# Setup of a graph-network kernel: two comparisons of 3125 columns on VectorE in place of GpSimd, step tables summed part by part over seven banks, banks cleared ahead of step counts

## The chip, the cores and the metric

The kernel runs on one core of one Trainium2 chip. The time is the device time of one execution in microseconds (us), and the number quoted is the median of several runs. A core has five engines with queues of their own: TensorE (PE in the profile; its weight loads are PEld), VectorE (DVE), ScalarE (ACT), GpSimd (POOL) and SyncE (SP), which issues transfers. They meet only at semaphores. SBUF is the on-chip memory, PSUM holds the results of matmuls in eight banks.

## The reference, cut to what matters

Four graph layers run one after the other over 3125 nodes of 96 features and 53125 edges, which are sorted by destination:

```python
x = x + L0_gnn(relu(layernorm(x)), edges)             # three graph convolutions
x = x + L1_gnn(relu(layernorm(x)), edges, edge_attr)  # messages per edge, summed at dst
x = x + L2_gnn(relu(layernorm(x)), edges)             # attention over the edges of a dst
x = x + L3_gnn(relu(layernorm(x)), edges)             # mean of the neighbours
```

`segment_sum(h[src], dst)` stands in all of them. The kernel turns it into matmuls with a matrix of counts: how many edges go from node s to node d. That matrix is built once, at the start, and the change lies in what is computed ahead of it, from `src` and `dst` alone.

## The kernel before

**The stages.** Setup (0 to 59 us), the window loop that builds the matrix of counts (59 to 315 us), the three convolutions (to about 620 us), and then the other layers. All engines follow orders written out by hand; nothing is scheduled by a planner.

**The window loop.** The edges form T = 425 tiles of 125 edges, and the destinations NWIN = 157 windows of 20 nodes. A step is one tile in one window; there are S = 588. For each step VectorE makes two one-hot matrices (L666 and L667: an index row compared with a key per edge) and TensorE multiplies them into one of six PSUM banks (L1246). ScalarE moves a finished bank to `counts_T` and clears it (L1629, L1594). VectorE may be 15 steps ahead of TensorE (HOTS). While the loop runs, ScalarE also takes moments of X, the input, between windows (L1599), and GpSimd fetches rows of `dst`.

**The setup**, in which the keys of all steps are made:

- GpSimd writes index rows (iota) and identity matrices, and zeroes the first right one-hot (`onehotR[0]`, semaphore hots_zero). Then it compares an index row of 3125 int16 columns, which lies in X for the time being, with the last destination of each of the 125 runs of edges: L498 (>=) and L499 (>). TensorE sums the results over the lanes (L1212, 50 matmuls of one column). SyncE loads X only after that (L369, wait for runs_below_sum), since the index row lies there, and GpSimd writes its next index row (L501) after the same semaphore.
- VectorE works on rows of 425 numbers on one lane (L593 to L609) and reports step_rows. TensorE turns three of these rows into columns (L1206), while VectorE computes on `src` and `dst` as 85 lanes by 625 (L593 to L621). L593 and L594 are the two halves of a helper, `floor_div`, and so stand in several places.
- Five times (RC = 5 parts of 85 tiles, index c) VectorE makes the part's columns of `tq` (L625) and the rows of `sel` (L626, L627).
- TensorE sums over the five parts (L1221): eight tables of 125 lanes by 294 columns, one to a PSUM bank, each the sum of five matmuls. The matmul of part c reads only `tq[:, :, c, :]` and `sel[:, c, :]`. Bank 7 holds the sums of L1212 before that, which VectorE reads at L634, so the last table waits for run_rows_known (L637).
- VectorE makes the keys from the eight tables (L644 to L647, twice), and reports step_tables_used. ScalarE then counts with two Sign operations (L1612), TensorE turns the counts into rows (L1227, into bank 7) and clears the six banks of the window loop with matmuls by zeros (L1231). VectorE meanwhile makes a table of bank numbers (L649 to L654), takes the counts (L658), and starts the window loop when the six banks are clear (slot_free).

In this helper `link`, VectorE waits for each of its own results before it goes on:

```python
def link(ins):
    chain[0] += 1
    ins.then_inc(dve_chain, 1)
    dve.wait_ge(dve_chain, chain[0])
```

Of the kernel before, what the change touches and what calls it, by code (L numbers as in the profile page):

```python
# [17 lines left out]
ALU = mybir.AluOpType  # L18
# [4 lines left out]
N, E, D, DE = 3125, 53125, 96, 4  # L23
P = 125
# [7 lines left out]
BANKS = 6  # L32
# [3 lines left out]
RC, RR = 5, T // 5  # L36
# [30 lines left out]
def build_program(nc, x, dst_tiles, src_tiles, dst_lanes, dst_runs, src_runs, src_last_steps, edge_attr_T, weights_T,  # L67
# [3 lines left out]
    with ctx:  # L71
# [6 lines left out]
        def carver(region):  # L78
# [3 lines left out]
            def take(lanes, words):  # L82
# [48 lines left out]
        cols = take(RR, 3 * RC).rearrange("p (r c) -> p r c", r=3)  # L131
# [3 lines left out]
        sel = take(RR, RC * S // 2).bitcast(fp16).rearrange("p (c s) -> p c s", c=RC)  # L135
        sel_a = take(RR, S // 2).bitcast(fp16)
        tq = take(RR, 4 * RC * P // 2 ).bitcast(fp16).rearrange("p (q c i) -> p q c i", q=4, c=RC)
# [8 lines left out]
        iota_s = take(P, S // 2).bitcast(i16)  # L146
        below_words = take(P, 3126)
        below = below_words.bitcast(bf16).rearrange("p (q n) -> p q n", q=2)
        run_ring = take(P, 2 * T).bitcast(i32).rearrange("p (r t) -> p r t", r=2)
        node_edge, counted = take(P, 2 * B), take(P, 2 * B)  # L150
        run_last = take(P, 1).bitcast(i32)
# [7 lines left out]
        onehotR = [words[:, r * (B * W // 2):(r + 1) * (B * W // 2)].bitcast(fp16)  # L159
                   for words, n in ((hotsR, 8), (below_words, HOTS - 8)) for r in range(n)]  # L160
# [3 lines left out]
        iota_n = X[:, :, :].rearrange("p b c -> p (b c)").bitcast(i16)[:, 0:3126]  # L164
# [70 lines left out]
        PS = ctx.enter_context(nc.psum_tensor("PS", [128, 4096], fp32))  # L235
# [11 lines left out]
        slots = [PS[0:P, 512 * k:512 * k + B * W] for k in range(BANKS)]  # L247
# [79 lines left out]
        def before(it, c, end=NCH):  # L327
            return not isinstance(it, int) or 4 * it + c < end

        ld_edges, ld_rows, ld_w, ld_x, ld_p = sem("ld_edges"), sem("ld_rows"), sem("ld_w"), sem("ld_x"), sem("ld_p")  # L330
# [4 lines left out]
        step_rows, step_cols, tile_tables, step_tables, step_tables_used = (  # L335
            sem("step_rows"), sem("step_cols"), sem("tile_tables"), sem("step_tables"), sem("step_tables_used"))
        runs_below, runs_below_sum, run_rows_known, runs_counted = (
            sem("runs_below"), sem("runs_below_sum"), sem("run_rows_known"), sem("runs_counted"))
        run_rows_here = [sem(f"run_rows_here{k}") for k in range(2)]
        upto_cols, win_tables, win_iota, hots_zero = sem("upto_cols"), sem("win_tables"), sem("win_iota"), sem("hots_zero")  # L340
# [142 lines left out]
        def _(pool):  # L483
# [10 lines left out]
            pool.wait_ge(pool_consts, 7)  # L494
            pool.tensor_copy(identb[:, :], ident[:, :]).then_inc(pool_consts, 1)
            pool.memset(onehotR[0], 0.0).then_inc(hots_zero, 1)
            pool.wait_ge(ld_edges, 48)
            pool.tensor_scalar(below[:, 0, 0:N], iota_n[:, 0:N], run_last, None, ALU.is_ge).then_inc(runs_below, 1)  # L498
            pool.tensor_scalar(below[:, 1, 0:N], iota_n[:, 0:N], run_last, None, ALU.is_gt).then_inc(runs_below, 1)  # L499
            pool.wait_ge(runs_below_sum, 1)  # L500
            pool.iota(iota_w, pattern=[[1, B * W]], base=0, channel_multiplier=0).then_inc(win_iota, 1)  # L501
            pool.wait_ge(run_rows_known, 1)
# [3 lines left out]
            for q in range(2):  # L506
                for b in range(B):
                    n = q * B + b
# [75 lines left out]
        def _(dve):  # L584
            chain = [0]
# [6 lines that stand above are left out]
            def floor_div(out, in_, d):  # L592
                link(dve.tensor_scalar(out, in_, 1.0 / d, 0.5 / d - 0.5, ALU.mult, ALU.add))  # L593
                link(dve.tensor_scalar(out, out, ROUND, ROUND, ALU.add, ALU.subtract))  # L594
# [14 lines left out]
            dve.tensor_tensor(r_v, r_w0, r_o, ALU.subtract).then_inc(step_rows, 1)  # L609

            dve.wait_ge(ld_edges, 48)
            floor_div(f_q, e_src, P)
            link(dve.tensor_scalar(f_r, f_q, -float(P), None, ALU.mult))
            q3 = lambda k: tq[:, k, :, :].rearrange("p c i -> p (c i)")
# [9 lines left out]
            for c in range(RC):  # L624
                link(dve.tensor_scalar(tq[:, 3, c, :], ones[0:RR, :], cols[:, 2, c:c + 1], None, ALU.mult))  # L625
                link(dve.tensor_scalar(sel_a, iota_s[0:RR, :], cols[:, 0, c:c + 1], None, ALU.is_ge))  # L626
                ins = dve.scalar_tensor_tensor(sel[:, c, :], iota_s[0:RR, :], cols[:, 1, c:c + 1], sel_a, ALU.is_lt, ALU.mult)  # L627
                if c == RC - 1:
                    ins.then_inc(tile_tables, 1)
                else:  # L630
                    link(ins)

            dve.wait_ge(runs_below_sum, 1)
            link(dve.tensor_scalar(upto_pos[:, :, :], PS[0:P, 3584:3584 + 2 * B].rearrange("p (q b) -> p q b", q=2), float(P - 1), None, ALU.min))  # L634
# [4 lines left out]
            HALF = S // 2  # L639
# [560 lines left out]
        def _(pe):  # L1200
# [10 lines left out]
                for b in range(B):  # L1211
                    last = pe.matmul(PS[0:P, 3584 + q * B + b:3584 + q * B + b + 1], below[:, q, b * P:(b + 1) * P], ones_b, start=True, stop=True)  # L1212
            last.then_inc(runs_below_sum, 1)
            pe.wait_ge(tile_tables, 1)
            HALF = S // 2
            for h in range(2):
                for q in range(4):
                    if h == 1 and q == 3:
                        pe.wait_ge(run_rows_known, 1)
                    for c in range(RC):  # L1220
                        last = pe.matmul(PS[0:P, (4 * h + q) * 512:(4 * h + q) * 512 + HALF], tq[:, q, c, :],  # L1221
                                         sel[:, c, h * HALF:(h + 1) * HALF], start=(c == 0), stop=(c == RC - 1))
            last.then_inc(step_tables, 1)
            pe.wait_ge(step_tables_used, 1)
            pe.wait_ge(upto_cols, 2)
            for q in range(2):
                last = pe.matmul(PS[0:1, 7 * 512 + q * P:7 * 512 + (q + 1) * P], upto_col[:, q:q + 1], ident[:, :], start=True, stop=True)  # L1227
            last.then_inc(step_counts, 1)
            pe.wait_ge(hots_zero, 1)
            for k in range(BANKS):  # L1230
                last = pe.matmul(slots[k], onehotR[0][:, 0:P], onehotR[0], start=True, stop=True)  # L1231
            last.then_inc(slot_free, BANKS)
            pe.wait_ge(win_tables, 2)

            freed = pe.alloc_register("windows_freed")
# [559 lines left out]
```

## Time and profile before

| | |
|---|---|
| median of 3 runs | 1748.44 us (1747.42 to 1752.87) |
| the profiled execution | 1750.35 us |
| its span, first to last instruction | 1748.5 us |
| busy: PE, DVE, ACT, POOL | 77%, 73%, 43%, 47% of the span |
| mean granted TensorE clock | 0.874 |
| setup: first one-hot of the window loop | starts at 59.43 us |

The span is 1.85 us shorter than the execution's own time. A busy share over the whole span says little here, since the stages have different limits. For the setup the timeline is the view to read, one engine at a time: start, duration, instruction, and in brackets the idle time before it with what ended that.

### The profile page before, as it was taken

The page shows a single profiled execution, that of the slowest core. Times are in us where ns is not written, and L with a number is a line of the kernel's source. Part 1 is how long each engine was busy: PE and PEld are TensorE (multiplying, and loading weights), DVE is VectorE, ACT ScalarE, POOL GpSimd, SP SyncE. Part 2 cuts the span into 40 slices and gives each one's busy share as a digit, 9 for nine tenths or more (in the row PEclk, how much of TensorE's full clock was granted, in tenths as well). Part 3 has the DMA queues.
Part 4 walks back from the last instruction along what each step waited for, and adds up shares of the span by engine and source line. Part 5 has one row for each costly group of instructions (what it writes and reads, how often), then busy time and mean ns, then how long its engine had stood idle before and what let it go on. Part 6 is the DMA issues. An engine that isn't in the chain of part 4 may idle for free.

```text
span 1748.5 us, 24965 instructions
## 1 busy us (share of the span) xinstructions
PE 1348.3 (77%) x6709; PEld 839.3 (48%) x6709; DVE 1284.9 (73%) x3825; ACT 755.1 (43%) x1388; POOL 819.6 (47%) x655
## 2 busy tenths in 40 slices
PE   3656666689898956799999999999722577778593
PEld 3333333345454556476776676777622322222352
DVE  8899999711423164588899889988578999996635
ACT  0488888244343520133333333333101488889110
POOL 5132232000000007888888888888553378888001
PEclk9989888798999975699999999999556589999696
DMA  1111111133332104444444444444312000000001
GB/s 37 39 46 46 47 44 42 57 108 116 108 105 70 63 14 103 98 114 121 122 116 118 122 122 115 119 122 121 98 56 82 0 1 1 1 0 1 3 1 28
DMA packets 103788, 119.06 MB, mean 68 GB/s; under 512 B 54124, under 2 KB 95909, under 8 KB 103710
## 3 DMA queue, kind: packets, MB, share of 16 engines
q1 hardware_dynamic: 70366, 87.98, 16.0%
q0 software_dynamic: 33344, 30.15, 8.1%
q8 instruction: 36, 0.59, 0.1%
q14 instruction: 42, 0.34, 0.1%
HBM read 66.11 MB, written 51.49 MB: 67 GB/s over the span
## 4 chain that ended last, share of the span: by engine, by line
DVE 43%; PE 20%; DMA 14%; issue 9%; POOL 6%; ACT 3%; SPq 2%; DVEq 1%; POOLq 0%; ACTq 0%
PE PS L1298 10%; DVE arena L667 8%; DMA arena<-src_part,counts_T 7%; DVE arena L666 6%; POOL arena L545 5%; DVE PS L1081 5%; DVE arena L1102 4%; DMA running_sums<-arena 4%; DVE arena L943 3%; DVE arena L919 2%; PE PS L1336 2%; DVE arena L929 2%; DMA dst_part_at_first_edge<-zeros 2%; PE PS L1287 1%; POOL dst_part_at_first_edge L528 1%
## 5 line engine op out<-in xcount | busy, mean ns | idle before, releaser
L545 POOL DMA_INDIRECT arena<-src_part,counts_T x345 | 439.4, 1274 | 105.2 <-issue 72.9
L574 POOL TENSOR_TENSOR arena<-arena 125x500 f32<-125x500 f32 (+1 forms) x175 | 196.1, 1152 | 92.0 <-ACT arena L1712 91.0
L1246 PE MATMUL PS<-arena 125*125 125x500 f16 x588 | 165.1, 440 | 90.7 <-DVE arena L667 79.5
L1298 PE MATMUL PS<-counts_T,arena 125*96 125x500 f16 (+1 forms) x1050 | 217.7, 364 | 7.7 <-DVE arena L764 7.7
L1525 PE MATMUL PS<-arena 125*97 125x500 f32 (+1 forms) x350 | 176.9, 607 | 41.8 <-DVE arena L1102 34.3
L667 DVE TENSOR_SCALAR arena<-arena 125x500 f16<-125x500 int16 x588 | 203.6, 346 | 0.0
L528 POOL DMA_INDIRECT dst_part_at_first_edge<-arena,row_of x25 | 31.9, 1277 | 343.9 <-DVE arena L864 336.5
L1298 PEld LDWEIGHTS PS<-counts_T,arena 125*96 125x96 f16 x1050 | 120.3, 126 | 108.6 <-issue 37.2
L1246 PEld LDWEIGHTS PS<-arena 125*125 125x125 bf16 x588 | 91.4, 158 | 164.8 <-issue 138.5
L1454 PE MATMUL PS<-arena,counts_T 125*96 125x500 f16 x380 | 152.3, 401 | 17.3 <-DVE arena L919 17.2
L1682 ACT ACTIVATE arena<-arena 125x480 f32<-125x480 f32 x85 | 51.3, 604 | 264.1 <-DVE arena L967 264.0
L794 DVE TENSOR_TENSOR arena<-PS,arena 125x384 f32<-125x384 f32 (+1 forms) x21 | 10.8, 515 | 205.8 <-PE PS L1309 205.8
L511 POOL DMA_INDIRECT arena<-dst_runs,row_of x50 | 70.7, 1414 | 186.9 <-ACT arena L1590 169.2
L666 DVE TENSOR_SCALAR arena<-arena 125x125 bf16<-125x125 int16 x588 | 156.0, 265 | 2.0 <-PE PS L1231 1.5
L1455 PE MATMUL PS<-arena,counts_T 125*96 125x500 f16 x380 | 148.5, 391 | 0.0
L929 DVE SCALAR_TENSOR_TENSOR arena<-arena 125x96 f32<-125x96 f32 x424 | 134.3, 317 | 1.5 <-DMA arena<-dst_part_at_first_edge 1.4
L943 DVE SCALAR_TENSOR_TENSOR arena<-arena 125x96 f32<-125x96 f32 x424 | 134.1, 316 | 1.5 <-ACT arena L1682 0.7
L1427 PEld LDWEIGHTS PS<-W,counts_T 96*125 96x125 f32 x850 | 111.4, 197 | 39.7 <-issue 35.6
L1525 PEld LDWEIGHTS PS<-arena 125*97 125x97 f32 x350 | 51.0, 181 | 154.8 <-DVE arena L1102 142.4
L919 DVE TENSOR_SCALAR arena<-counts_T,node_id 125x500 f16<-125x500 int16 x380 | 122.5, 386 | 2.4
L1418 PE MATMUL PS<-counts_T,eW 5*96 5x125 f32 x850 | 116.6, 281 | 4.8 <-DMA counts_T<-edge_attr_T 4.8
L1712 ACT ACTIVATE arena<-arena 125x500 f32<-125x500 f32 (+1 forms) x175 | 115.2, 659 | 10.9 <-PE PS L1525 10.6
(336 smaller groups left out, 2590.6 us busy)
## 6 DMA issues: line engine op xcount, KB each, us to landing
dst_part_at_first_edge<-zeros SPq DMA_DIRECT2D x120, 166.0 KB
arena<-dst_part_at_first_edge SPq DMA_DIRECT2D x85, 234.4 KB
running_sums<-arena SPq DMA_DIRECT2D x85, 234.4 KB
arena<-src_part,counts_T POOLq DMA_INDIRECT x345
counts_T<-src_last_steps SPq DMA_DIRECT2D x21, 244.1 KB
lent_counts<-counts_T SPq DMA_DIRECT2D x6, 762.9 KB
counts_T<-lent_counts SPq DMA_DIRECT2D x6, 762.9 KB
X<-x SPq DMA_DIRECT2D x2, 1171.9 KB
```

What stands on the lines that cost most here:

```text
L545: pool.indirect_dma_start(out=Z[:, slot, k, :], out_offset=None, in_=P_dram, in_offset=bass.IndirectOffsetOnAxis(ap=src_idx[:, i * G + k:i ...
L574: pool.tensor_tensor(v, v, dst_rows[:, k % 2, 0, 0:nn], ALU.add).then_inc(att_added, 1)
L666: dve.tensor_scalar(onehotL[:, r, :], iota_w[:, 0:P], keyL[:, s:s + 1], None, ALU.is_equal)
L667: dve.tensor_scalar(onehotR[r], iota_w[:, :], keyR[:, s:s + 1], None, ALU.is_equal).then_inc(onehots, 1)
L919: dve.tensor_scalar(src_hot[hot_slot(q, b)], src_16, node_id[:, b:b + 1], None, ALU.is_equal).then_inc(src_hots, 1)
L929: dve.scalar_tensor_tensor(QB[:, slot, k, :], prev, same[:, bass.ds(i * G + k, 1)], Dr[:, slot, k, :], ALU.mult, ALU.add).then_inc(q_step, 1)
L943: dve.scalar_tensor_tensor(SO[:, slot, k, :], prev, same[:, bass.ds(i * G + k, 1)], y, ALU.mult, ALU.add).then_inc(s_step, 1)
L1246: pe.matmul(PS[0:P, bass.ds(regs[j], B * W)], onehotL[:, hot(s), :], onehotR[hot(s)], start=False, stop=True, skip_group_check=True).then_ ...
L1298: last = pe.matmul(PS[0:D, 512 * (k % 2):512 * (k % 2) + nn], SPL[:, s, b, :] if isinstance(b, int) else SPL[:, s, bass.ds(b, 1), :].rearr ...
L1454: pe.matmul(gathered, PH[:, 0, b, :], src_hot[hot_slot(q, b)], start=b == 0, stop=False)
L1455: pe.matmul(gathered, PH[:, 1, b, :], src_hot[hot_slot(q, b)], start=False, stop=b == B - 1).then_inc(src_hots_used, 1)
L1525: pe.matmul(PSO[k % 2][:, 0:nn], HS[:, i, :], att[:, j % SLOTS, 0:nn], start=i == 0, stop=i == B - 1).then_inc(att_psum, 1)
```

## The change

Three edits in the setup; the rest of the kernel is the same, with line numbers three lower.

1. The two comparisons go from GpSimd to VectorE, behind step_rows and the wait for the edges. Operands and results are the same. They need no `link`.
2. VectorE reports each part c of the tables on its own (tile_tables goes up to 5). TensorE runs over the parts in the outer loop and over seven banks in the inner one, so that seven sums are open at a time, and sums the table of bank 7 afterwards. The number of matmuls stays 40.
3. The six banks are cleared right behind step_tables_used, before TensorE waits for ScalarE's counts, and no longer after the counts have been turned.

```diff
 # GpSimd
             pool.memset(onehotR[0], 0.0).then_inc(hots_zero, 1)
-            pool.wait_ge(ld_edges, 48)
-            pool.tensor_scalar(below[:, 0, 0:N], iota_n[:, 0:N], run_last, None, ALU.is_ge).then_inc(runs_below, 1)
-            pool.tensor_scalar(below[:, 1, 0:N], iota_n[:, 0:N], run_last, None, ALU.is_gt).then_inc(runs_below, 1)
             pool.wait_ge(runs_below_sum, 1)
 # VectorE
             dve.wait_ge(ld_edges, 48)
+            dve.tensor_scalar(below[:, 0, 0:N], iota_n[:, 0:N], run_last, None, ALU.is_ge).then_inc(runs_below, 1)
+            dve.tensor_scalar(below[:, 1, 0:N], iota_n[:, 0:N], run_last, None, ALU.is_gt).then_inc(runs_below, 1)
             floor_div(f_q, e_src, P)
...
-                ins = dve.scalar_tensor_tensor(sel[:, c, :], iota_s[0:RR, :], cols[:, 1, c:c + 1], sel_a, ALU.is_lt, ALU.mult)
-                if c == RC - 1:
-                    ins.then_inc(tile_tables, 1)
-                else:
-                    link(ins)
+                dve.scalar_tensor_tensor(sel[:, c, :], iota_s[0:RR, :], cols[:, 1, c:c + 1], sel_a, ALU.is_lt, ALU.mult
+                                         ).then_inc(tile_tables, 1)
+                dve.wait_ge(tile_tables, c + 1)
 # TensorE
-            pe.wait_ge(tile_tables, 1)
             HALF = S // 2
-            for h in range(2):
-                for q in range(4):
-                    if h == 1 and q == 3:
-                        pe.wait_ge(run_rows_known, 1)
-                    for c in range(RC):
-                        last = pe.matmul(PS[0:P, (4 * h + q) * 512:(4 * h + q) * 512 + HALF], tq[:, q, c, :],
-                                         sel[:, c, h * HALF:(h + 1) * HALF], start=(c == 0), stop=(c == RC - 1))
+            for c in range(RC):
+                pe.wait_ge(tile_tables, c + 1)
+                for n in range(7):
+                    pe.matmul(PS[0:P, n * 512:n * 512 + HALF], tq[:, n % 4, c, :],
+                              sel[:, c, n // 4 * HALF:(n // 4 + 1) * HALF], start=(c == 0), stop=(c == RC - 1))
+            pe.wait_ge(run_rows_known, 1)
+            for c in range(RC):
+                last = pe.matmul(PS[0:P, 7 * 512:7 * 512 + HALF], tq[:, 3, c, :], sel[:, c, HALF:2 * HALF], start=(c == 0), stop=(c == RC - 1))
             last.then_inc(step_tables, 1)
             pe.wait_ge(step_tables_used, 1)
+            pe.wait_ge(hots_zero, 1)
+            for k in range(BANKS):
+                last = pe.matmul(slots[k], onehotR[0][:, 0:P], onehotR[0], start=True, stop=True)
+            last.then_inc(slot_free, BANKS)
             pe.wait_ge(upto_cols, 2)
             for q in range(2):
                 last = pe.matmul(PS[0:1, 7 * 512 + q * P:7 * 512 + (q + 1) * P], upto_col[:, q:q + 1], ident[:, :], start=True, stop=True)
             last.then_inc(step_counts, 1)
-            pe.wait_ge(hots_zero, 1)
-            for k in range(BANKS):
-                last = pe.matmul(slots[k], onehotR[0][:, 0:P], onehotR[0], start=True, stop=True)
-            last.then_inc(slot_free, BANKS)
             pe.wait_ge(win_tables, 2)
```

VectorE's order between the rows on one lane and the work on 85 lanes, before (the names are the regions written and read, with the shape written; the brackets name the semaphores waited for):

```order
L606 TENSOR_TENSOR counts_T<-counts_T,arena 1x425 [waits dve_chain]
L607 MEMSET counts_T 1x425 [waits dve_chain]
L608 COPY counts_T<-counts_T 1x424 [waits dve_chain]
L609 TENSOR_TENSOR counts_T<-counts_T 1x425 [waits dve_chain]
L593 TENSOR_SCALAR counts_T<-counts_T 85x625 [waits ld_edges]
L594 TENSOR_SCALAR counts_T<-counts_T 85x625 [waits dve_chain]
```

The same place of the changed kernel:

```order
L603 TENSOR_TENSOR counts_T<-counts_T,arena 1x425 [waits dve_chain]
L604 MEMSET counts_T 1x425 [waits dve_chain]
L605 COPY counts_T<-counts_T 1x424 [waits dve_chain]
L606 TENSOR_TENSOR counts_T<-counts_T 1x425 [waits dve_chain]
L609 TENSOR_SCALAR arena<-X,arena 125x3125 [waits ld_edges]
L610 TENSOR_SCALAR arena<-X,arena 125x3125
L590 TENSOR_SCALAR counts_T<-counts_T 85x625
L591 TENSOR_SCALAR counts_T<-counts_T 85x625 [waits dve_chain]
```

The two comparisons (L609, L610) have come in between, and took the wait for the edges with them.

TensorE's order in the setup, from the sums over the runs to the clearing of the banks, before:

```order
L1212 MATMUL PS<-arena 125x1 [waits runs_below]
L1212 MATMUL PS<-arena 125x1 x49
L1221 MATMUL PS<-counts_T 125x294 [waits tile_tables]
L1221 MATMUL PS<-counts_T 125x294 x34
L1221 MATMUL PS<-counts_T 125x294 [waits run_rows_known]
L1221 MATMUL PS<-counts_T 125x294 x4
L1227 MATMUL PS<-ident,arena 1x125 [waits upto_cols,step_tables_used]
L1227 MATMUL PS<-ident,arena 1x125
L1231 MATMUL PS<-arena 125x500 [waits hots_zero]
L1231 MATMUL PS<-arena 125x500 x5
```

And in the changed kernel, where the two rows of L1215 stand five times in a row:

```order
L1209 MATMUL PS<-arena 125x1 [waits runs_below]
L1209 MATMUL PS<-arena 125x1 x49
L1215 MATMUL PS<-counts_T 125x294 [waits tile_tables]
L1215 MATMUL PS<-counts_T 125x294 x6
...
L1219 MATMUL PS<-counts_T 125x294 [waits run_rows_known]
L1219 MATMUL PS<-counts_T 125x294 x4
L1224 MATMUL PS<-arena 125x500 [waits hots_zero,step_tables_used]
L1224 MATMUL PS<-arena 125x500 x5
L1228 MATMUL PS<-ident,arena 1x125 [waits upto_cols]
L1228 MATMUL PS<-ident,arena 1x125
```

The 40 matmuls of the tables now stand in groups of 7, 7, 7, 7, 7 and 5 with a wait ahead of each, and the clearing (L1224) has passed the turning of the counts (L1228).

## Rows read from the trace of the kernel before

**Rows 1.** Chain of waits, 39 to 60 us: start, us, what

```profile
39.71 10.07 PE PS L1221 x40
...
53.85 1.66 ACT arena L1612 x4
...
59.43 0.29 DVE arena L666
```

**Rows 2.** Timeline of DVE, 7 to 32 us: start, duration, instruction

```profile
7.71 0.59 DVE L605 TENSOR_TENSOR counts_T<-counts_T 1x425 f32<-1x425 f32 x1
8.33 6.69 DVE L606 TENSOR_TENSOR counts_T<-counts_T,arena 1x425 f32<-1x425 f32 x1
15.17 0.41 DVE L607 MEMSET counts_T<- 1x425 f32 x1
...
16.70 6.62 DVE L609 TENSOR_TENSOR counts_T<-counts_T 1x425 f32<-1x425 f32 x1
23.25 1.82 DVE L593 TENSOR_SCALAR counts_T<-counts_T 85x625 f32<-85x625 int32 x1
...
27.50 0.48 DVE L593 TENSOR_SCALAR counts_T<-counts_T 85x625 f32<-85x625 int32 x1
...
30.40 0.81 DVE L621 TENSOR_TENSOR counts_T<-counts_T 85x625 f16<-85x625 f32 x1
```

**Rows 3.** Timeline of POOL, 8 to 25 us

```profile
8.22 8.21 POOL L498 TENSOR_SCALAR arena<-X,arena 125x3125 bf16<-125x3125 int16 x1 [1.74 <-DMA arena<-dst_runs]
16.43 8.30 POOL L499 TENSOR_SCALAR arena<-X,arena 125x3125 bf16<-125x3125 int16 x1
```

**Rows 4.** Groups of DVE by shape, whole span: busy us, mean ns

```profile
L667 DVE TENSOR_SCALAR arena<-arena 125x500 f16<-125x500 int16 x588 | 203.6, 346 | 0.0
L666 DVE TENSOR_SCALAR arena<-arena 125x125 bf16<-125x125 int16 x588 | 156.0, 265 | 2.0 <-PE PS L1231 1.5 <-PE PS L1246 0.2
```

**Rows 5.** Timeline of PE, 10 to 84 us

```profile
23.38 4.46 PE L1206 MATMUL PS<-ones,counts_T 1*85 1x1 f32 x30 [23.38 <-DVE counts_T L609]
27.76 5.49 PE L1212 MATMUL PS<-arena 125*125 125x1 bf16 x50
...
56.56 2.76 PE L1231 MATMUL PS<-arena 125*125 125x500 f16 x6
60.21 5.28 PE L1246 MATMUL PS<-arena 125*125 125x500 f16 x12 [0.89 <-DVE arena L667]
...
80.13 2.76 PE L1246 MATMUL PS<-arena 125*125 125x500 f16 x12 [2.88 <-DVE arena L667]
```

**Rows 6.** Durations (ns, min/median/max) of the matmuls of lines L1221 and L1231

```profile
L1221 PE MATMUL PS<-counts_T x40: 450/453/504, 39.7 to 49.3; 85*125 85x294 f16 x40
L1231 PE MATMUL PS<-arena x6: 622/622/677, 56.6 to 58.7; 125*125 125x500 f16 x6
```

**Rows 7.** Timeline of DVE, 32 to 60 us

```profile
32.17 0.83 DVE L627 SCALAR_TENSOR_TENSOR counts_T<-arena,counts_T 85x588 f16<-85x588 int16 x1
...
34.08 0.83 DVE L627 SCALAR_TENSOR_TENSOR counts_T<-arena,counts_T 85x588 f16<-85x588 int16 x1
...
38.83 0.83 DVE L627 SCALAR_TENSOR_TENSOR counts_T<-arena,counts_T 85x588 f16<-85x588 int16 x1
...
57.54 0.40 DVE L658 TENSOR_SCALAR arena<-PS 1x250 int32<-1x250 f32 x1
```

**Rows 8.** Windows: us, busy PE, PEld, DVE, ACT, POOL (instructions), PEclk, DMA share, GB/s

```profile
39.70:49.80 10.10, 10.06 (x40) 8.98 (x40) 0.63 (x4) 0.00 (x0) 0.38 (x1) 1.00 0.38 91
...
59.40:313.10 253.70, 163.03 (x579) 90.33 (x580) 253.20 (x1176) 212.56 (x536) 69.81 (x51) 0.87 0.15 43
...
420.00:520.00 100.00, 94.11 (x526) 53.28 (x525) 29.55 (x60) 43.21 (x49) 0.00 (x0) 0.96 0.33 108
```

**Rows 9.** Timeline of SP and ACT: the issues behind X's load, and X's first reader

```profile
33.60 14.03 SPq L371 DMA_DIRECT2D node_row_params<-bias_rows  x4
...
62.24 0.27 ACT L1599 ACTIVATE bn_rows<-X 125x96 f32<-125x96 f32 x1
```

## The prediction, made before the changed kernel had run

> **What bounds the kernel now.** I read four views, in this order. First the windows over the stages: in the window loop DVE is busy for 253.20 of 253.70 us [rows 8], so this stage starts when its first one-hot can be made and then lasts as long as DVE takes. All after it waits for its results. So whatever the setup loses or gains moves the rest of the kernel, if nothing later hangs on another clock. Second the chain of waits: the reader is to see that it goes from the tables (L1221, 10.07 us on PE) over ScalarE's counts (L1612) to the first one-hot at 59.43 us [rows 1]; the last thing ahead of that is the clearing of the banks, 56.56 to 59.32 [rows 5]. Third the timeline of DVE in the setup: DVE is never idle for long from 7.71 to 31.2 us, but two of its instructions last far too long. L605 and L609 are one operation in one form, a sum of 425 numbers on one lane; the first takes 0.59 us, the second 6.62 [rows 2]. Fourth the timeline of POOL: L498 and L499 run from 8.22 to 24.73 us [rows 3], and just the instructions of DVE in that stretch are long.
>
> **Part 1, the comparisons.** On before's clock I rebuild the stretch of DVE from the start of L606 (8.33) to the end of the first L593 on 85 lanes (23.25 + 1.82 = 25.07), 16.74 us [rows 2]. Without POOL beside it: L606 0.59 (as L605); L607 0.41, unchanged; L608 0.4, an estimate from L607's 0.41 for a row of the same length, against the 1.1 us that lie between the end of L607 and the start of L609; L609 0.59; L593 0.48, as the same form takes at 27.50 [rows 2]. The gaps between them are some 0.3 in all. That is 2.8 us in place of 16.74, so 13.9 go.
>
> What comes in is two comparisons of 3125 columns on DVE, which the trace does not show. The nearest rows are the one-hots, which are the same operation, int16 in and 16 bits out: 125 columns take 265 ns, 500 take 346 [rows 4]. That is 81 ns for 375 columns, 0.22 ns each, hence 346 + 2625 x 0.22 = 0.92 us for 3125, both 1.85 us. The lower end is the same slope with the second hidden a little behind the first, 1.7. The upper end is a rate without that speed: L621 takes 0.81 us for 625 columns and L605 0.59 for 425 [rows 2], 1.1 ns a column, so 0.81 + 2500 x 0.0011 = 3.56 us, both 7.1. I take 1.85, by the row of the same form; what differs is that the key is an int32 and 3125 is odd (125 is odd too). Part 1 gives 13.9 - 1.85 = 12.05 us, at the worst 6.8.
>
> Does the move make something else late? TensorE's L1206 waits for L609, so it starts with it: L609 now ends at about 10.5. L1206 lasts 4.4 us and L1212 5.5 [rows 5], so they fill 10.6 to 20.5; the comparisons end at 12.4, before L1212 is reached. DVE needs L1206's results first at L623, behind L621, which ended at 31.2 [rows 2] and now ends at 31.2 - 12.05 = 19.2; they are there at 15.0. The first part of the tables comes at 20.9, when L1212 has just ended. GpSimd's L501 and the load of X hang on L1212 too. X was issued just ahead of 33.6 and is now at 20.6; SP's next issues, which had to wait behind it, ended at 47.63 [rows 9]. So I estimate that X is there 14 us after its issue, at 35. Its first reader on ACT comes at 62.24 - 20 = 42. Nothing waits.
>
> **Part 2, the tables.** The 40 matmuls stay. Before, all come behind the last L627, which ends at 39.66 [rows 7]; the last of them ends at 49.78 [rows 1]. In before's clock the first part is ready at 32.17 + 0.83 = 33.00. A group of seven takes as long as the period tells: (10.07 - 0.45) / 39 = 0.246 us [rows 1, 6], times 7 = 1.72. DVE brings a part every 1.58 us ((39.66 - 34.91) / 3, from the ends of the second and the fifth L627 [rows 7]), so TensorE has it before it is free, but for the second, ready at 34.91 where TensorE is free at 34.8. From 34.95 on 33 matmuls run without a break: 32 x 0.246 + 0.45 = 8.3, to 43.3. run_rows_known hangs on four small operations of DVE behind its last part, and bank 7 is reached only at 42: no limit. DVE starts L644 (L641 in the changed kernel) at 43.3 in place of 49.8: part 2 gives 6.45 us. The open question is whether seven open sums, a new bank with each matmul, cost anything. L1231 goes to a new bank with each of its six: (2.76 - 0.62) / 5 = 0.428 us a matmul of 500 columns [rows 5, 6], against (5.28 - 0.62) / 11 = 0.424 of L1246, which stays in a bank for several [rows 5]. So I take 0; the upper end is that each matmul takes its full 0.45 us, which makes the loss of rival 3.
>
> **Part 3, the clearing.** Now the six matmuls start right behind step_tables_used (53.8, where ScalarE starts on the same semaphore [rows 1]) and no longer behind L1227. They last 2.76 us with the tail of the last, and the next matmul can follow 6 x 0.43 = 2.6 after the first: at 56.4. ScalarE's counts are there at 53.85 + 1.66 = 55.5 [rows 1]. L1227 stood between 55.5 and the clearing at 56.56 [rows 5], 1.0 us, so it ends at 57.4. L658, which waits for it, started only at 57.54, since DVE had the table of bank numbers to make; so it still starts there, and ends at 57.94 [rows 7]. The one-hots follow it at once: 57.94 in place of 59.43, 1.5 us. What is late next is L658 itself, so clearing still faster would bring nothing. TensorE has its first loop matmul at 60.21 [rows 5], 2.3 us behind L658; even if that stays so, DVE can be 15 steps ahead, and a step lasts 253.7 / 588 = 0.43, so that is over 6 us.
>
> **The sum.** 12.05 + 6.45 + 1.5 = 20.0 us off the profiled execution: 1750.35 - 20.0 = 1730.3. That execution stands 1.9 above the median of the runs, so the median should be 1748.44 - 20.0 = 1728.4. The first one-hot should start at 59.43 - 20.0 = 39.4 us.
>
> **Rivals.**
>
> 1. *The low clock ends during the tables.* L1221 gives 294 columns in 0.246 us, 1.2 columns a ns: the lower level of 1.2 GHz, though the granted clock reads 1.00 there [rows 1, 8]. TensorE had been busy with L1206 and L1212 from 23.4 to 33.2, then idle for 6.5 us, and then ran ten us without a break at the low level. At 80 us twelve matmuls of 500 columns take 2.76 us where they took 5.28 at 60 us [rows 5], so 294 columns would take about 0.13. Now TensorE runs from 10.6 to 31 with hardly a gap. If the clock rises in it, the last 12 matmuls behind the last part end at 39.66 + 11 x 0.13 + 0.4 = 41.5 in place of 43.3, 1.8 us more, and the time is 1726.6. The Trainium skill, page "TensorE: Matmul & The Clock Gate", section on the clock gate, says that the array is throttled by default and that activity releases the throttle; it speaks for this rival, and the ten busy us at the low level in this trace speak against it. 12%.
> 2. *The comparisons lose the fast rate* because of the int32 key: 7.1 for 1.85, so 1733.7. The reason against it is the row of the same form. 10%. A rate half-way is within the forecast's own range.
> 3. *Seven open banks don't pipeline.* 35 matmuls at 0.45 from 33.1, and five at 0.246: 50.1, so that part 2 gives nothing or -0.3, and the time is 1735.1. L1231 speaks against it. 2%.
> 4. *The change doesn't do what it says*: L606 and L609 are long for another reason than POOL's comparisons. Then part 1 costs 1.85 in place of giving 12.05, and the time is 1742.3. The pair L605 and L609 speaks against it, and L607, which reads nothing and stays at 0.41 in the same stretch. The Trainium skill, page "SBUF — State Buffer", section "Who interferes with whom", says that a VectorE operation with two SBUF inputs, or in a two-port mode, is shut out by a GpSimd operation that reads SBUF, for its whole length. By that rule L606 should have ended at 16.43 and not at 15.02, so it isn't exact here; it would make the same sum. 2%.
> 5. *Slower: the clock is lost in the convolutions.* All stages start 20 us earlier, and the clock that TensorE is granted in them may come out otherwise. From 420 to 520 us TensorE is busy for 94% at a granted clock of 0.96 [rows 8], so this is the place where it would cost. A matmul of 500 columns at the low level costs (5.28 - 2.76) / 12 = 0.21 us more [rows 5]. From 96 such matmuls on, nothing of the gain is left; 150 cost 31.5 us, and the time is 1759.9. Against it: the work there is the same, with the same gaps. 2%.
>
> **How the numbers follow.** The forecast has the other 72%: 1728.4, by itself 1725.5 to 1731.5, which is the spread of half a comparison's price (up to 1.7) and of the measurement (the three runs of before lie within 5.5 us, two of them within 1.0). The range takes in rivals 1 and 2 with that spread: 1724 to 1736. A change of this kernel's time under 0.3%, 5.2 us, can't be told from none. Faster by more: the forecast and rivals 1 to 4, less a little for what I don't see, 96%; within: 2%; slower: 2%.
>
> **What would show it.** Step 1: L603 and L606 of the changed kernel at about 0.6 us, L605 at 0.4, and L609 and L610 at 0.9 each; L622 starts near 19.2. Step 2: DVE's first table at 31.3, with TensorE busy nearly without a break from 20.9, 0.246 us a matmul. Step 3: the first one-hot follows L655 (L658 before) at once, near 39.4, and the window loop then lasts the same 253.7 us. I am wrong if DVE's rows stay long without POOL beside them, if the comparisons take over 1.5 us each, or if the first one-hot comes 20 us earlier and the end doesn't.

## The result, and the profile after

The changed kernel takes 1738.14 us (median of 5 runs, 1736.76 to 1740.97) against 1752.87 of the kernel before in the same session; the ratio of the two means is 0.9925 with a 95% interval of 0.9903 to 0.9947. It is faster, by 13 us (9 to 17 by the interval) and not by 20: the direction was right, the range of 1724 to 1736 was missed. The profiled execution took 1740.97 us, 9.4 below the profiled one of before; its span is 1739.2.

I cut both spans at the first one-hot of the window loop and at the reciprocal behind its last one (L670, now L667). First the kernel before, then the changed one: window in us, its length, busy PE, PEld, DVE, ACT, POOL, granted clock, DMA share, GB/s.

```profile
0.00:59.43 59.43, 23.62 (x130) 20.32 (x130) 43.93 (x61) 2.93 (x5) 24.18 (x18) 1.00 0.15 37
59.43:313.13 253.70, 163.06 (x580) 90.35 (x581) 253.23 (x1177) 212.59 (x536) 69.78 (x51) 0.87 0.15 43
313.13:1748.50 1435.37, 1161.62 (x6001) 728.63 (x5999) 987.77 (x2589) 539.57 (x848) 725.67 (x587) 0.87 0.26 74
```

```profile
0.00:38.98 38.98, 23.61 (x130) 20.09 (x130) 31.46 (x64) 2.93 (x5) 6.53 (x15) 1.00 0.23 56
38.98:303.56 264.58, 166.94 (x575) 92.01 (x576) 253.79 (x1177) 210.76 (x533) 88.33 (x51) 0.83 0.14 41
303.56:1739.20 1435.64, 1161.62 (x6005) 727.90 (x6003) 983.11 (x2589) 540.48 (x851) 727.65 (x587) 0.87 0.26 74
```

The setup is 20.45 us shorter, all that comes behind the loop is the same within 0.3, and the loop is 10.88 us longer, though DVE is busy in it for the same 253 us. Together that is the 9.3 us between the two spans. So DVE waits in a stage in which it never waited. POOL is busy for 18.5 us more there. The timelines of POOL, ACT and DVE in the changed kernel show why:

```profile
39.38 19.09 POOL L508 DMA_INDIRECT arena<-dst_runs,row_of  x1 [10.86 <-DVE arena L655]
58.77 1.21 POOL L508 DMA_INDIRECT arena<-dst_runs,row_of  x1 [0.31 <-issue]
```

```profile
45.55 0.58 ACT L1591 ACTIVATE PS<-ones 125x500 f32<-125x500 f32 x1
62.07 0.65 ACT L1587 ACTIVATE arena<-arena 125x425 int32<-125x425 int32 x1 [15.94 <-DMA arena<-dst_runs,row_of]
```

```profile
38.64 0.41 DVE L655 TENSOR_SCALAR arena<-PS 1x250 int32<-1x250 f32 x1
38.98 0.24 DVE L663 TENSOR_SCALAR arena<-arena 125x125 bf16<-125x125 int16 x1
39.14 0.33 DVE L664 TENSOR_SCALAR arena<-arena 125x500 f16<-125x500 int16 x1
...
56.82 0.33 DVE L664 TENSOR_SCALAR arena<-arena 125x500 f16<-125x500 int16 x1
64.60 0.26 DVE L663 TENSOR_SCALAR arena<-arena 125x125 bf16<-125x125 int16 x1 [7.45 <-PE PS L1243]
```

GpSimd's first indirect transfer, the fetch of rows of `dst` that ScalarE counts between windows, takes its engine 19.09 us. In the kernel before it took 1.44:

```profile
58.28 1.44 POOL L511 DMA_INDIRECT arena<-dst_runs,row_of  x1 [17.41 <-DVE arena L658]
60.03 1.21 POOL L511 DMA_INDIRECT arena<-dst_runs,row_of  x1 [0.30 <-issue]
```

ScalarE stands in its queue before the counting of the third window (L1587), so it evicts and clears no bank for 15.94 us. TensorE runs out of banks, VectorE out of its 15 one-hots of lead, at 57.15. The transfer's instruction ends at 58.47, 1.3 us after VectorE has stopped. Then the data land, ScalarE counts at 62.07, and VectorE goes on at 64.60.

### The profile page after: what moved, and what is told of

Its sections match the earlier page's. It is cut to its first block, busy times and chain, and to the rows that moved or that the text cites. A ratio compares the mean times of both kernels' runs of the same rounds, so it can differ in the third digit from the quotient of the medians.

```text
span 1739.2 us, 24966 instructions
## 1 busy us (share of the span) xinstructions
PE 1352.2 (78%) x6709; PEld 840.0 (48%) x6709; DVE 1268.4 (73%) x3827; ACT 754.2 (43%) x1388; POOL 822.5 (47%) x653
## 4 chain that ended last, share of the span: by engine, by line
DVE 39%; PE 22%; DMA 16%; issue 9%; POOL 7%; ACT 3%; SPq 2%; DVEq 1%; ACTq 0%; POOLq 0%
PE PS L1295 10%; DMA arena<-src_part,counts_T 8%; DVE arena L664 7%; POOL arena L542 7%; DVE arena L663 6%; DVE PS L1078 5%; DVE arena L1099 4%; DVE arena L940 3%; PE PS L1333 2%; DMA running_sums<-arena 2%; DMA dst_part_at_first_edge<-zeros 2%; DVE arena L926 1%; DVE arena L916 1%; PE PS L1273 1%; DMA arena<-dst_runs,row_of 1%
## 5 line engine op out<-in xcount | busy, mean ns | idle before, releaser
L1243 PE MATMUL PS<-arena 125*125 125x500 f16 x588 | 170.7, 452 | 98.0 <-DVE arena L664 71.3
L508 POOL DMA_INDIRECT arena<-dst_runs,row_of x50 | 88.1, 1762 | 172.0 <-ACT arena L1587 160.8
L663 DVE TENSOR_SCALAR arena<-arena 125x125 bf16<-125x125 int16 x588 | 156.9, 267 | 10.8 <-PE PS L1243 10.2
L1099 DVE SCALAR_TENSOR_TENSOR arena<-PS,counts_T 125x500 f32<-125x500 f32 (+1 forms) x175 | 108.4, 623 | 17.2 <-ACT PS L1717 16.9
L1709 ACT ACTIVATE arena<-arena 125x500 f32<-125x500 f32 (+1 forms) x175 | 115.1, 659 | 12.5 <-PE PS L1522 12.2
```

The costliest lines, as they stand in the source:

```text
L663: dve.tensor_scalar(onehotL[:, r, :], iota_w[:, 0:P], keyL[:, s:s + 1], None, ALU.is_equal)
L1099: dve.scalar_tensor_tensor(att[:, j % SLOTS, 0:nn], EXPS[j % ESLOTS][:, 0:nn], WEIGHT_BOUND, CT[:, i, n0:n0 + nn], ALU.min, ALU.mult).then ...
L1243: pe.matmul(PS[0:P, bass.ds(regs[j], B * W)], onehotL[:, hot(s), :], onehotR[hot(s)], start=False, stop=True, skip_group_check=True).then_ ...
```

## The experiments

Three series on three chips; each ratio is against the kernel before on the same chip. "Starved" is a transfer whose instruction lasts 18 us or more on GpSimd.

| run | what | first one-hot | first transfer beside the one-hots | loop, us | us | ratio (95%) |
|---|---|---|---|---|---|---|
| changed kernel | edits 1, 2, 3 | 38.98 | 19.09 us, starved | 264.6 | 1738.1 | 0.9925 (0.9903 to 0.9947) |
| e1_first_two_early | + two transfers early | 38.99 | 20.11, starved | 265.7 | 1739.0 | 0.9943 (0.9923 to 0.9963) |
| e2_clear_late | edits 1, 2 | 40.50 | 1.44 | 253.4 | 1728.0 | 0.9888 (0.9856 to 0.992) |
| e3_clear_ahead_alone | edit 3 | 57.89 | 19.12, starved | 264.6 | 1757.5 | 1.0055 (1.0037 to 1.0074) |
| e4_pause_at_step_5 | + pause in the train | 38.99 | 3.09 | 258.7 | 1732.3 | 0.9908 (0.9874 to 0.9942) |
| e6_gap_ahead | + gap of 0.14 us at its head | 39.20 | 1.44 | 255.0 | 1725.4 | 0.988 (0.9859 to 0.99) |
| e7_gap_at_step_5 | + gap of 0.04 us in it | 38.99 | 3.09 | 254.5 | 1731.6 | 0.9908 (0.9891 to 0.9924) |
| e8_early_and_clear_late | edits 1, 2, early transfers | 40.49 | 1.55 | 253.2 | 1726.6 | 0.9882 (0.9865 to 0.9898) |
| e9_comparisons_alone | edit 1 | 46.94 | 1.44 | 254.2 | 1736.8 | 0.9933 (0.9916 to 0.995) |
| e10_tables_alone | edit 2 | 52.98 | 1.44 | 254.0 | 1736.5 | 0.9949 (0.9928 to 0.997) |
| e11_early_and_gap | + early transfers, gap | 39.19 | 1.48 | 254.2 | 1725.5 | 0.9885 (0.9858 to 0.9913) |
| e12_nop_ahead | + nop at the head | 38.98 | 18.17, starved | 263.9 | 1736.7 | 0.9917 (0.9882 to 0.9951) |

"+" is against the changed kernel. "Loop" is cut as above, from the first one-hot to the reciprocal behind the last; it is 253.7 in the kernel before. The eight traces without a starved transfer and without the pause, that of before included, have 253.2 to 255.0 us there, the four with one 263.9 to 265.7. What lies behind the loop takes 1428.5 to 1435.6 us in these thirteen traces. That spread of 7 us is not the change's, and it lies in every difference of two times; the loop and the first one-hot are the sharper measures.

### Is the first transfer starved, or is it only late by a clock of its own?

Theory S, in all the expectations below: VectorE's one-hots starve the transfer, which comes out only when they stop. Its rival F: the first transfer is late by a time of its own, whatever VectorE does.

**Two transfers early**, out of the one-hots' way:

```diff
-            pool.wait_ge(win_tables, 2)
             for q in range(2):
                 for b in range(B):
                     n = q * B + b
+                    if n == 2:
+                        pool.wait_ge(win_tables, 2)
                     if n >= 2:
                         pool.wait_ge(runs_counted, n - 1)
```

> The changed kernel, with GpSimd's first two indirect transfers issued right behind run_rows_known (about 28.1 us, where VectorE idles until 30.9) in place of behind win_tables. Theory S (starved): the first indirect transfer of GpSimd (19.09 us in the changed kernel, 1.44 in the one before) can't be got out while VectorE's one-hots follow each other without a gap; here it lasts 1.2 to 1.5 us, no stall of 7.45 us comes in the window loop, the first one-hot stays at 39.0, the loop's one-hots end at about 293, and the time is 20 us below the kernel before. Theory F (fixed time): GpSimd's first indirect transfer comes out only at about 58 us after the start, whatever VectorE does; here it would last from 28 to about 58, the stall stays and the time is that of the changed kernel (13 us below before).

Neither theory held as written. The timeline of POOL in this run:

```profile
28.71 1.44 POOL L509 DMA_INDIRECT arena<-dst_runs,row_of  x1 [0.20 <-issue]
30.46 1.21 POOL L509 DMA_INDIRECT arena<-dst_runs,row_of  x1 [0.31 <-issue]
48.30 20.11 POOL L509 DMA_INDIRECT arena<-dst_runs,row_of  x1 [16.64 <-ACT arena L1588]
68.72 1.21 POOL L509 DMA_INDIRECT arena<-dst_runs,row_of  x1 [0.30 <-issue]
```

The first goes out at 28.71 us in 1.44, so F is dead: there is no fixed time. But now the third is starved, the first one issued amid one-hots, and the stall comes after all. It isn't the first transfer that is special; it is the time at which it comes.

**Banks cleared late** (the third edit undone: the clearing stands behind `step_counts` again):

> The changed kernel with its third edit undone: the banks are cleared after the step counts, so that VectorE idles for 1.5 us just when GpSimd issues its first indirect transfer. S: the transfer's instruction lasts 1.4 us as before, the first one-hot comes at 40.5, no stall in the loop, 19 us below the kernel before, so 6 to 8 us faster than the changed kernel although its first one-hot is 1.5 us later. F: the instruction lasts until about 58, the loop stalls until 64.6 and the time is that of the changed kernel.

As S expects: 0.9888, 19.6 us below before, with a first one-hot that is 1.5 us later than in the changed kernel. In POOL's and DVE's timelines the transfer's instruction begins in the 1.49 us in which DVE waits for the clearing:

```profile
39.34 1.44 POOL L508 DMA_INDIRECT arena<-dst_runs,row_of  x1 [10.83 <-DVE arena L655]
41.09 1.21 POOL L508 DMA_INDIRECT arena<-dst_runs,row_of  x1 [0.31 <-issue]
```

```profile
38.62 0.40 DVE L655 TENSOR_SCALAR arena<-PS 1x250 int32<-1x250 f32 x1
40.50 0.28 DVE L663 TENSOR_SCALAR arena<-arena 125x125 bf16<-125x125 int16 x1 [1.49 <-PE PS L1228]
```

**The third edit alone**, on the kernel before (the clearing moved ahead of `pe.wait_ge(upto_cols, 2)`, nothing else):

> The kernel before with the third edit alone. S: the first one-hot comes at 57.95 in place of 59.43, but the first indirect transfer, issued at about 58.3 among them, lasts some 19 us and the loop stalls for 7 to 10 us: 6 to 8 us SLOWER than before. F: the transfer goes out in 1.4 us and the time is 1.5 us below before.

It is slower than before, 1.0055 (1.0037 to 1.0074), 10 us. The stall comes with this edit and nothing else:

```profile
58.30 19.12 POOL L511 DMA_INDIRECT arena<-dst_runs,row_of  x1 [17.46 <-DVE arena L658]
77.72 1.21 POOL L511 DMA_INDIRECT arena<-dst_runs,row_of  x1 [0.30 <-issue]
```

**A pause of VectorE at step 5**, when the transfer has waited since 39.4:

```diff
             for s in range(S):
+                if s == 5:
+                    dve.wait_ge(run_rows_here[0], 16)
```

> The changed kernel in which VectorE waits, ahead of the one-hots of step 5 (about 41.2 us), until GpSimd's first indirect transfer has landed. S: the transfer's instruction ends about 1.3 us after VectorE stops, near 42.5, its data are there at about 46, VectorE idles for 4 to 5 us there and stalls no more: 15 to 16 us below before. F: the instruction ends at about 58 all the same, VectorE idles for 20 us and the time is about that of the kernel before.

```profile
39.39 3.09 POOL L508 DMA_INDIRECT arena<-dst_runs,row_of  x1 [10.88 <-DVE arena L655]
```

```profile
40.84 0.33 DVE L666 TENSOR_SCALAR arena<-arena 125x500 f16<-125x500 int16 x1
45.81 0.26 DVE L665 TENSOR_SCALAR arena<-arena 125x125 bf16<-125x125 int16 x1 [4.64 <-DMA arena<-dst_runs,row_of]
```

The instruction ends at 42.48, 1.3 us after VectorE stops, and DVE idles for 4.6 us. The ratio of 0.9908 is 16 us: S again.

### What lets a transfer in?

One question was left. In the kernel before, DVE is busy for 253.20 of the loop's 253.70 us [rows 8], and the 50 transfers, 49 of them issued beside the one-hots, last 1414 ns in the mean; in the changed kernel the mean is 1762, which is the one starved transfer. The groups of the two pages, first before and then changed:

```profile
L511 POOL DMA_INDIRECT arena<-dst_runs,row_of x50 | 70.7, 1414 | 186.9 <-ACT arena L1590 169.2
```

```profile
L508 POOL DMA_INDIRECT arena<-dst_runs,row_of x50 | 88.1, 1762 | 172.0 <-ACT arena L1587 160.8
```

So one-hots as such lock nobody out. From 59.43 to 205.36 us DVE has no gap in the kernel before, and 29 transfers get in. In the changed kernel the 49 behind the stall take 1.6 us at most. Nor is it the moment within a pair of one-hots, which come every 0.42 us: the unhindered transfers of the kernel before begin in every part of that period. What the three starved transfers have in common is a train of one-hots that was joined to the operation ahead of it: L663 starts at 38.98, before L655 has ended at 39.05. I had two theories, S1 (a transfer has to get in while VectorE is idle) and S2 (it is the train's head that decides).

**A gap of 0.1 us ahead of the train:**

```diff
             dve.wait_ge(win_iota, 1)
             dve.wait_ge(slot_free, BANKS)
+            dve.wait_ge(win_tables, 2)
```

> The changed kernel in which VectorE waits for the end of its own last setup operation (L655) ahead of the first one-hot: a gap of 0.1 us or so, and no real idle time. Theory S1 (the transfer must be issued while VectorE is idle): the first indirect transfer is issued 0.3 us after the gap and is starved for some 19 us as in the changed kernel, 11 us below before. Theory S2 (it is the train of one-hots that was joined to the operation ahead without a gap, whose rows are 7 to 10 ns shorter, that lets nobody in): the one-hots' rows are 248 and 338 ns in place of 240 and 331, the transfer's instruction lasts 1.2 to 1.6 us, no stall comes, 20 us below before.

The timelines of DVE and POOL:

```profile
38.65 0.41 DVE L655 TENSOR_SCALAR arena<-PS 1x250 int32<-1x250 f32 x1
39.20 0.26 DVE L664 TENSOR_SCALAR arena<-arena 125x125 bf16<-125x125 int16 x1
...
40.22 0.70 DVE L665 TENSOR_SCALAR arena<-arena 125x500 f16<-125x500 int16 x1
```

```profile
39.39 1.44 POOL L508 DMA_INDIRECT arena<-dst_runs,row_of  x1 [10.88 <-DVE arena L655]
41.13 1.28 POOL L508 DMA_INDIRECT arena<-dst_runs,row_of  x1 [0.31 <-issue]
48.13 1.51 POOL L508 DMA_INDIRECT arena<-dst_runs,row_of  x1 [5.72 <-ACT arena L1588]
```

VectorE waits for its own last operation and starts 0.14 us behind its end, in place of 0.07 ahead of it. The transfer, issued at 39.39 as before, is out in 1.44 us, and costs VectorE one operation of 0.70 in place of 0.34. One line, 0.2 us in the setup, and the loop lasts 254.96 us: 0.988. S1 fell. One detail of S2 fell as well: the one-hots' rows from 42 us on are 240 ns as in the starved train (240/242/246), so their length doesn't tell the two kinds apart.

**The gap in the train**, ahead of step 5 (`dve.wait_ge(onehots, 5)`):

> The changed kernel in which VectorE waits, ahead of the one-hots of step 5, for the end of its own one-hots of step 4: again a gap of some 0.1 us, at about 41.2 us, with the indirect transfer waiting since 39.4. S1: the gap is too short or lets the transfer in by chance only; its instruction lasts some 19 us if not. S2: the transfer gets in at the gap and its instruction ends at about 42.4, 3.0 us after its start (as with the pause of 4.6 us there, 3.09), no stall comes in the loop, and the time is 20 us below before, less 0.1.

```profile
40.83 0.33 DVE L666 TENSOR_SCALAR arena<-arena 125x500 f16<-125x500 int16 x1
41.20 0.26 DVE L665 TENSOR_SCALAR arena<-arena 125x125 bf16<-125x125 int16 x1
...
41.79 0.77 DVE L666 TENSOR_SCALAR arena<-arena 125x500 f16<-125x500 int16 x1
```

The step comes 0.11 us late, which leaves VectorE idle for 0.04 us, and the transfer that had waited since 39.39 is out at 42.48. The profiled execution took 1726.59 us, as S2 expects; the three others took 1729.87, 1733.35 and 1733.25, and have no trace. By the ratio, 0.9908, the kernel is 16 us below before, where S2 expected 20. Perhaps the transfer doesn't get in each time; that stays open.

**Early transfers with the banks cleared late**, and **early transfers with the gap**: the first transfer amid one-hots is now nine us into the train.

> GpSimd's first two transfers early, as in the run of that name, and the banks cleared late, so that VectorE idles for 1.5 us ahead of its one-hots but no transfer is issued in it. The first transfer amid one-hots is the third, at about 49. S1 (a transfer must first have got in during idle time, close to the train's start): it is starved for 19 to 20 us, the loop stalls, 8 us below before. S2 (a train that starts after a gap lets transfers in): it lasts 1.2 to 1.6 us, no stall, 19 us below before.

> The changed kernel with GpSimd's first two transfers early and a gap of 0.1 us ahead of the first one-hot (VectorE waits for its own last setup operation). The first transfer amid one-hots is the third, at about 48.5, nine us into a train that nothing has interrupted. S2 (a gap at the head of the train is enough for all of it): it lasts 1.2 to 1.6 us, no stall, 20 us below before. S2b (a gap lets in only what is issued close to it): it is starved for about 19 us and the time is 9 us below before, as with the early transfers alone.

POOL's third transfer in the one and in the other, to be held against 20.11 us of the early transfers alone:

```profile
48.71 1.55 POOL L509 DMA_INDIRECT arena<-dst_runs,row_of  x1 [17.04 <-ACT arena L1588]
```

```profile
48.73 1.48 POOL L509 DMA_INDIRECT arena<-dst_runs,row_of  x1 [17.06 <-ACT arena L1589]
```

Both are as S2 says: a gap at the head, 1.49 or 0.14 us, is enough for transfers eight to nine us later, with nothing to interrupt the train in between.

**A nop in place of the wait** (`dve.engine_nop()` ahead of the first one-hot):

> The changed kernel with an engine_nop, an operation without data that VectorE's engine receives, ahead of the first one-hot in place of a wait. If it opens the same gap (first one-hot at 39.1 or later, its row 0.25 us or more), the first transfer lasts 1.4 us and the time is 20 us below before. If the one-hots start at 38.98 as in the changed kernel, it is starved for 19 us and the time is 11 us below before.

```profile
39.37 18.17 POOL L508 DMA_INDIRECT arena<-dst_runs,row_of  x1 [10.87 <-DVE arena L655]
```

```profile
38.98 0.24 DVE L664 TENSOR_SCALAR arena<-arena 125x125 bf16<-125x125 int16 x1
```

The first one-hot starts at 38.98, so there is no gap, and the transfer lasts 18.17 us. It isn't quite so simple, though: the five executions took 1737.09, 1727.49, 1736.71, 1726.7 and 1738.26. Only the first has a trace; by their times, two of the five went without the stall. Whether a joined train locks the transfer out can be a matter of small differences in time; by their times, it did so in each of the five executions of the changed kernel (1736.76 to 1740.97) and the six of the third edit alone (1755.37 to 1759.12).

One thing isn't separated. The operation to which every locking train is joined is the same each time: L655 (L658 in the kernel before), which reads one lane from PSUM. A gap ends the overlap and also cuts this operation off from the one-hots behind it. Whether a train joined to another operation locks GpSimd out, no run shows.

### What the other two edits give

> The kernel before with the first edit alone (comparisons on VectorE). Banks are cleared late, so that the first transfer is issued in 1.5 us of idle time; both S1 and S2 expect no stall. By the rows of the changed kernel the first one-hot comes at 59.43 - 12.2 = 47.2 us, and the time is 12 us below before.

> The kernel before with the second edit alone (tables summed part by part over seven banks). No stall is expected, since the banks are cleared late and VectorE idles 1.5 us ahead of its one-hots. By the rows of the changed kernel TensorE needs 10.1 us from the first part on and starts with it 6.5 us earlier: first one-hot at 53.0, 6.4 us below before.

First the comparisons alone, then the tables alone:

```profile
46.94 0.28 DVE L665 TENSOR_SCALAR arena<-arena 125x125 bf16<-125x125 int16 x1 [1.48 <-PE PS L1230]
```

```profile
52.98 0.30 DVE L664 TENSOR_SCALAR arena<-arena 125x125 bf16<-125x125 int16 x1 [1.48 <-PE PS L1229]
```

Comparisons alone: first one-hot at 46.94, 12.5 us earlier, the ratio 0.9933 gives 11.7. Tables alone: first one-hot at 52.98, 6.45 us earlier, the ratio 0.9949 gives 8.9 with 5 to 13 in its interval. Both as expected.

The version with the gap, one line beside the three edits, has the lowest median: 1725.4 us, 0.988 (0.9859 to 0.99) of the kernel before, and below the changed kernel, whose interval begins at 0.9903. It can't be told from e2, e8 and e11 (0.9888, 0.9882, 0.9885), whose intervals overlap with its own.

## Why the prediction was wrong, point by point

**Part 1, comparisons: right.** Timeline of DVE in the changed kernel, to be read against [rows 2]:

```profile
8.33 0.59 DVE L603 TENSOR_TENSOR counts_T<-counts_T,arena 1x425 f32<-1x425 f32 x1
...
9.92 0.59 DVE L606 TENSOR_TENSOR counts_T<-counts_T 1x425 f32<-1x425 f32 x1
10.44 1.02 DVE L609 TENSOR_SCALAR arena<-X,arena 125x3125 bf16<-125x3125 int16 x1
11.38 1.02 DVE L610 TENSOR_SCALAR arena<-X,arena 125x3125 bf16<-125x3125 int16 x1
12.33 0.47 DVE L590 TENSOR_SCALAR counts_T<-counts_T 85x625 f32<-85x625 int32 x1
```

L603 and L606 fall from 6.7 and 6.6 to 0.59 us, the comparisons cost 1.89 where 1.85 stood, and the first L590 ends at 12.80 in place of 25.07: 12.27, where 12.05 stood. Each comparison's row lasts 1.02 us, not 0.92, but they overlap by 0.08. Rivals 2 and 4 are out. One reading in rival 4 was loose: an operation that had been shut out for the whole of L498 would have started at 16.43 and not ended there. Both sums end 1.41 us ahead of the comparison beside them, L606 at 15.02 for 16.43 and L609 at 23.32 for 24.73. How exact the ends of GpSimd's rows are, no run shows.

**Part 2, tables: right.** Timeline of PE, against [rows 5]:

```profile
20.77 8.84 PE L1215 MATMUL PS<-counts_T 85*125 85x294 f16 x35 [0.33 <-DVE counts_T L626]
29.40 1.43 PE L1219 MATMUL PS<-counts_T 85*125 85x294 f16 x5
34.92 2.76 PE L1224 MATMUL PS<-arena 125*125 125x500 f16 x6 [4.09 <-DVEq L645]
37.62 0.99 PE L1228 MATMUL PS<-ident,arena 125*1 125x125 f32 x4
```

From 20.77 to 30.83 are 10.06 us for 40 matmuls, as before, at the low level of the clock all along (8.84 us for 35 is 0.25 each), although TensorE was busy from 10.6 on. DVE takes the first table at 30.87, 18.94 us earlier than before; less part 1 that is 6.67, where 6.45 stood. Rivals 1 and 3 are out.

**Part 3, clearing: right up to the first one-hot, and there it failed.** L655 starts at 38.64 and the one-hots at 38.98; 39.4 was forecast, the whole setup gives 20.45 where 20.0 stood, and this part gives 1.51 of it. But the step "The one-hots follow it at once: 57.94 in place of 59.43, 1.5 us" priced only what VectorE and TensorE do, and the search for what would be late next named L658 and TensorE, not GpSimd. In the kernel before, the 1.49 us that DVE waits ahead of its one-hots are the time in which GpSimd issues its first transfer, at 58.28. The edit took that time away and joined the train to L655. So the sign "the window loop then lasts the same 253.7 us" failed: it lasted 264.58. The term of part 3 is not 1.5 us gained but some 10 lost (third edit alone, 1.0055; in the changed kernel 1.5 gained in the setup and 10.9 lost in the loop). Without the stall the sum stands. With the gap ahead the setup is 20.24 us shorter and the loop 1.26 longer, 19.0 in all, and the ratio of 0.988 gives 21 (17 to 25), where 20.0 was forecast. With the banks cleared late, where parts 1 and 2 alone promise 18.5, the setup gives 18.9, and the ratio of 0.9888 gives 19.6 (14 to 25).

**Rival 5** (a clock lost in the convolutions) is out: the window behind the loop lasts 1435.64 us for 1435.37, and less than that in every other trace. It had the right form, one mechanism that gives back what the setup gains, and the wrong place.

The Trainium skill, page "SBUF — State Buffer", section "SBUF: two separate sides", says that while VectorE runs an operation in a two-port mode, GpSimd cannot write the descriptors of its own transfers. I drew on that page for rival 4 and did not turn it round on GpSimd's transfers. Taken word for word it would not have given the result either: 49 of the 50 transfers of the kernel before are issued beside the same one-hots, and the 50 last 1.41 us in the mean. The lockout of a whole train is shown here only for trains joined to the operation ahead. Whether the one-hots are operations in such a mode, whether it is a shared port that is held, and how it is handed over at a gap, no run here shows.

## What to carry to other kernels

An idle time of the engine that bounds a stage may be what lets another engine in; before closing it, look at which instructions of the others begin in it, indirect transfers of GpSimd above all. When a saving in one stage is given back in the next, cut both spans at the same events and ask which engine is busy longer for the same count of instructions: POOL's 88.33 for 69.78 us, x51 in both, led straight to the row. And a train of short VectorE operations beside which GpSimd has to issue transfers should begin behind a wait that opens a gap; 0.14 us was enough here, in both kernels that had it.

## What the runs showed of the hardware that was not expected

- A train of VectorE compares that started 0.07 us before the end of the operation ahead kept GpSimd's indirect transfer from going out for 18 to 20 us, until VectorE stopped; with a gap of 0.14 us at its head the same train let it out in 1.44 us, and a gap of 0.04 us in the middle of a locking train let out the transfer that was waiting (one trace). It doesn't lock each time: with a nop at its head, two of five executions were as short as if it hadn't.
- Beside two comparisons on GpSimd (8.21 and 8.30 us) a VectorE sum of 425 numbers lasts 6.6 us for 0.59, while a memset stays at 0.41. The same comparisons take 1.02 us each on VectorE.
- TensorE stayed at the lower level of its clock, 0.25 us a matmul of 294 columns, from 20.8 to 30.8 us, after having been busy since 10.6 with hardly a pause (until 20.4 with matmuls of one column), while the granted clock read 1.00 for the whole setup. The reading and the matmuls don't agree there: at the upper level 294 columns should take about 0.13 us, an estimate from the twelve matmuls at 80 us [rows 5].
